# An LSTM recurrence with a routed expert layer, rebuilt in units of 16 steps, with its weights split in the mixture stage

**Profiler page.** How to read it: one execution, slowest core, us unless ns; L and a number is a source line. 1 busy time by engine, 2 the same in 40 slices (tenths; PEclk the granted TensorE clock), 3 DMA queues, 4 the chain that set the end, 5 groups by cost and what they waited for, 6 DMA issues and landing times. The chain is left out here.

```text
span 2987.3 us, 83760 instructions
## 1 busy us (share of the span) xinstructions
PE 2697.1 (90%) x27862; PEld 2088.7 (70%) x27862; DVE 2053.5 (69%) x6915; ACT 1412.0 (47%) x4046; POOL 717.8 (24%) x1892
## 2 busy tenths in 40 slices
PE   3999999899999999999999765788989898989887
PEld 2788888678888888888888544555555555555553
DVE  7666666566667666666767466777777777777775
ACT  2554555455555555555555533334443434343331
POOL 2000000022222222222222155333333333333331
PEclk7999999999999999999999855666666666665557
DMA  4333333265555554655555300000000000000000
GB/s 145 124 127 120 112 113 120 79 225 183 167 164 196 183 162 160 204 174 162 180 183 176 102 1 0 3 4 4 4 4 4 4 4 4 4 4 4 5 4 9
DMA packets 128870, 270.41 MB, mean 91 GB/s; under 512 B 17755, under 2 KB 46683, under 8 KB 122427
## 3 DMA queue, kind: packets, MB, share of 16 engines
q1 hardware_dynamic: 125756, 254.86, 26.3%
q0 software_dynamic: 1152, 8.39, 0.7%
q10 hardware_dynamic: 1888, 6.30, 0.6%
HBM read 173.03 MB, written 96.47 MB: 90 GB/s over the span
## 5 line engine op out<-in xcount | busy, mean ns | idle before, releaser
L889 POOL TENSOR_TENSOR prob<-prob,rinv 128x512 f32<-128x512 f32 x256 | 259.9, 1042 | 825.4 <-DVE rinv L935 823.7
L1328 ACT ACTIVATE forget<-f_ps 128x16 f32<-128x16 f32 x512 | 94.8, 185 | 559.8 <-DVE f_ps L1525 559.5
L1412 POOL COPY hist<-hs 128x32 f16 x512 | 168.6, 329 | 702.8 <-DVE hs L1540 702.8
L1180 PE MATMUL f_ps<-hs,whl 128*128 128x8 f16 x2048 | 136.1, 172 | 157.4 <-DVE hs L1536 154.3
L825 ACT ACTIVATE prob<-prob,nmax 128x512 f32<-128x512 f32 x256 | 184.5, 721 | 164.3 <-DVE nmax L927 164.3
L1180 PEld LDWEIGHTS f_ps<-hs,whl 128*128 128x128 f16 x2048 | 94.4, 105 | 190.5 <-DVE hs L1536 189.2
L1249 PE MATMUL ffn_ps<-weh,hist 128*128 128x512 f16 x512 | 223.3, 538 | 0.0
L942 DVE COPY dist<-dist_ps 128x320 f32<-128x320 f32 x256 | 124.9, 488 | 120.5 <-PE dist_ps L645 120.5
L1337 ACT ACTIVATE tc<-cells 128x16 f32<-128x16 f32 x512 | 114.2, 223 | 180.3 <-DVE cells L1533 180.3
L1533 DVE TENSOR_TENSOR_SCAN cells<-steps 128x48 f32<-128x48 f32 x512 | 161.6, 316 | 52.7
L1536 DVE TENSOR_TENSOR hs<-out_gate,tc 128x16 f16<-128x16 f32 x512 | 90.6, 177 | 148.3 <-ACT tc L1337 148.3
(11 more groups left out here) (235 smaller groups left out, 8215.4 us busy)
## 6 DMA issues: line engine op xcount, KB each, us to landing
skew<-dist SPq DMA_DIRECT2D x256, 320.0 KB, 2.8
prob<-skew SPq DMA_DIRECT2D x256, 256.0 KB, 2.8
raw<-in_w_dram SPq DMA_DIRECT2D x48, 1024.0 KB, 5.1
part<-context SPq DMA_DIRECT2D x34, 1024.0 KB, 5.5
context<-split POOLq DMA_DIRECT2D x8, 1024.0 KB, 4.9
x_raw<-in_xT_dram SPq DMA_DIRECT2D x8, 512.0 KB, 5.7
x<-in_xT_dram ACTq DMA_DIRECT2D x4, 1024.0 KB, 9.5
raw_w<-in_wqkvo_dram SPq DMA_DIRECT2D x4, 1024.0 KB, 7.0
```

The lines of the kernel that those rows point to most:

```text
L889: pool.tensor_tensor(prob[:, i, :], prob[:, i, :], rinv[:, i:i + 1].to_broadcast([P, L]), ALU.mult).then_inc(prob_done, 1)
L1180: pe.matmul(bank[:, (g - g0) * 2 * B:(g - g0) * 2 * B + B], whl[:, k, g * P:(g + 1) * P], hs[:, slot, k, 0:B], start=False, stop=False, sk ...
L1412: pool.tensor_copy(dst.rearrange("p (s k b) t -> p s k (b t)", s=2, k=KD), hs[:, (i + 1) % 4, :, :].rearrange("p k (s b) -> p s k b", s=2) ...
```

**Old kernel.**

| what | value |
|---|---|
| time, median of 3 runs | 2989.24 us (2988.91 to 2990.45) |
| profiled execution, its own time | 2989.06 us |
| its span | 2987.3 us |
| busy share of the span: TensorE, VectorE, ScalarE, POOL | 90%, 69%, 47%, 24% |
| 0 to 1600 us: TensorE busy, granted clock | 1533.96 us, 0.98 |
| 0 to 1600 us: VectorE, POOL busy | 1076.19 us, 270.19 us |
| 1900 to 2840 us: TensorE busy, granted clock | 832.52 us of 940, 0.65 |
| 2800 to 2840 us: granted clock | 0.50 |

**Computes.**

```python
# x1 = x + attention(...), (8, 512, 256); h, c: (8, 256); Wx, Wh: (256, 1024)
for t in range(512):
    i, f, o, g = split(x1[:, t] @ Wx + h @ Wh + b)
    c = sigmoid(f) * c + sigmoid(i) * tanh(g)
    h = sigmoid(o) * tanh(c)
    hidden[:, t] = h
logits = hidden @ router_w + router_b            # 8 experts
e, gate = argmax(logits), max(softmax(logits))
out = x1 + gate * (hidden @ expert_w[e] + expert_b[e])
```

**Change tried.** The recurrence is divided in units of 16 steps, each one tile of 128 tokens (16 steps x 8 batch rows), and its loop turns over two units. The hidden states are written straight into a ring of 32 steps, from which the products of the next step, the router and the experts read them; the copy into a history is gone. The input share of the next unit is made in matmuls of 128 columns, four in each of steps 3 to 14, evicted by ScalarE and split by POOL a gate chunk at a time. The experts of the unit before are spread as two, two, two and one matmuls of 512 columns over each four steps; their weighted additions are one of 128 columns in every step in place of eight of 256. Router operations partly move into VectorE's wait for the tanh. After step 512 one tile is left. Gate weights are split by POOL in pieces of 512 columns during the mixture and stay in SBUF; expert weights are split there too, stored in DRAM in 16 bits, and loaded at the start of the recurrence.

The diff, cut to its core (the whole change replaces the recurrence function; the functions that it replaces stand above):

```diff
+            def split_chunk(raw, hi, lo, parts):
+                for a, z, up in parts:
+                    then(pool.tensor_scalar(raw[:, a:z], raw[:, a:z], up, None, ALU.mult))
+                then(pool.tensor_copy(hi, raw))
+                then(pool.tensor_tensor(lo, raw, hi, ALU.subtract))
...
+            def gate_chunk(n):
+                m, k, half = n // 4, n // 2 % 2, n % 2
+                cols = slice(CHUNK * half, CHUNK * (half + 1))
+                fetch(chunk[:, :], later.gate_sources[m][k * P:(k + 1) * P, cols])
+                hi, lo = later.gate_tiles[m]
+                split_chunk(chunk[:, :], hi[:, k, cols], lo[:, k, cols],
+                      ((0, 2 * P, UP), (2 * P, 4 * P, 2 * UP)) if half == 0 else ((0, CHUNK, UP),))
+            def expert_chunk(n):
+                k, cols = n // 4, slice(CHUNK * (n % 4), CHUNK * (n % 4 + 1))
+                fetch(chunk[:, :], later.expert_w[k * P:(k + 1) * P, cols])
+                pool.wait_ge(chunk_out, 16 * stores[0])
+                split_chunk(chunk[:, :], chunk16[:, 0, :], chunk16[:, 1, :], ((0, CHUNK, UP),))
+                for part in range(2):
+                    keep(later.experts16[part, k, :, cols], chunk16[:, part, :])
...
+            for b in range(B):
                 pool.wait_ge(split_done, b + 1)
-                pool.dma_start(context[bass.ds(b, 1)].rearrange("b p s k l -> p (b s k l)"),
-                               split[:, :, :, :].rearrange("p s k l -> p (s k l)").bitcast(F32)
-                               ).then_inc(context_out, 16)
+                pool.dma_start(context[b:b + 1].rearrange("b p s k l -> p (b s k l)"),
+                               split[:, :, :, :].rearrange("p s k l -> p (s k l)").bitcast(F32)).then_inc(context_out, 16)
                 pool.wait_ge(context_out, 16 * b + 16)
                 pool.nop().then_inc(context_free, 1)
+                if b == 0:
+                    small_things()
+                if b < 4:
+                    gate_chunk(2 * b)
+                    gate_chunk(2 * b + 1)
+                elif b < 6:
+                    for n in range(4):
+                        expert_chunk(4 * (b - 4) + n)
+                elif b == 6:
+                    for n in range(4):
+                        row_chunk(n)
...
+        def turns(eng, body):
+            body(0, first=True)
+            with eng.Fori(1, SUBS // 2 - 1) as u:
+                body(u)
+            body(SUBS // 2 - 1, last=True)
...
+        def share_step(n):
+            return 3 + n // 4
+        def x_of(sub):
...
+            with sp.Fori(0, SUBS // 2) as u:
+                for odd in range(2):
+                    m, par = 2 * u + odd, 1 - odd
+                    sp.wait_ge(acc_step, 16 * m + 24)
+                    dst = out[:, bass.ds(SB * m, SB), :].rearrange("b t d -> t b d")
+                    sp.dma_start(dst, acc[:, par, :]).then_inc(out_sent[par], 16)
...
+            def share_term(sub, n):
+                c, n = divmod(n, 6)
+                bank = share_ps[c % 2]
+                if n == 0:
+                    if isinstance(sub, int) and sub == 0:
+                        if c > 1:
+                            pe.wait_ge(now_done, c - 1)
+                    else:
+                        pe.wait_ge(share_done, GC * (sub - 1) + c + 1)
+                    if c == 0:
+                        pe.wait_ge(xs_done, sub + 1)
+                w, x, k = [(w, x, k) for w, x in ((wxh, xs_h), (wxh, xs_l), (wxl, xs_h)) for k in range(KD)][n]
+                mm = pe.matmul(bank[:, 0:SB * B], w[:, k, P * c:P * (c + 1)],
+                               x[:, k, :, :].rearrange("p t b -> p (t b)"), start=(n == 0), stop=(n == 5))
+                if n == 5:
                     mm.then_inc(share_full, 1)
...
+            def hidden(par, part, k):
+                return hs[:, k, part, (1 - par) * SB * B:(2 - par) * SB * B]
...
+            def expert_pair(m, par, p, a, z):
+                bank, cols = ffn_ps[p % 2], slice(2 * D * p, 2 * D * (p + 1))
                 for n in range(a, z):
                     if n == 0:
+                        pe.wait_ge(acc_step, 16 * m + 4 * p + 4)
                         pe.matmul(bank[:, :], ones2[:, :], rows[:, cols], start=True, stop=False)
                         continue
                     part, w, k = [(part, w, k) for part, w in ((0, weh), (1, weh), (0, wel)) for k in range(KD)][n - 1]
+                    mm = pe.matmul(bank[:, :], hidden(par, part, k), w[:, k, cols], start=False, stop=(n == 6))
                     if n == 6:
                         mm.then_inc(ffn_full, 1)
...
+            def side(sub, par, i, routing, sharing):
+                m = sub - 1
+                if routing and i == 0:
+                    if isinstance(sub, int) and sub == 1:
+                        pe.wait_ge(experts_in, 48)
+                    route(m, par)
                 if routing and i == 1:
+                    turn_x1(m)
+                if routing:
+                    expert_pair(m, par, i // 4, 2 * (i % 4), min(2 * (i % 4) + 2, 7))
+                if sharing:
+                    for n in range(6 * GC):
+                        if share_step(n) == i:
+                            share_term(sub + 1, n)
...
+            def step(sub, par, i, routing, sharing):
+                T, slot = SB * sub + i, (SB * par + i - 1) % RING
+                if i == 0:
+                    pe.wait_ge(now_done, GC * sub + GC)
+                pe.wait_ge(f_done, T + 1)
+                put_share(par, i, f_ps, 0, 2)
+                pe.wait_ge(update_ready, 2 * T + 2)
+                put_share(par, i, gi_ps, 2, 6)
+                pe.wait_ge(hi_ready, T + 1)
+                low_products(f_ps, slot, 0, 2)
+                low_products(gi_ps, slot, 2, 6)
+                pe.wait_ge(lo_ready, T + 1)
+                high_products(f_ps, slot, 0, 2).then_inc(f_full, 1)
+                high_products(gi_ps, slot, 2, 6).then_inc(gi_full, 1)
+                pe.wait_ge(o_done, T + 1)
+                put_share(par, i, o_ps, 6, 8)
+                low_products(o_ps, slot, 6, 8)
+                high_products(o_ps, slot, 6, 8).then_inc(o_full, 1)
+                side(sub, par, i, routing, sharing)
+            def body(u, first=False, last=False):
+                for par in range(2):
+                    for i in range(SB):
+                        step(2 * u + par, par, i, not (first and par == 0), not (last and par == 1))
...
+            for n in range(6 * GC):
+                share_term(0, n)
+            turns(pe, body)
+            pe.wait_ge(lo_ready, L + 1)
+            for i in range(SB):
+                side(SUBS, 0, i, True, False)
...
+            def take_share(sub, c):
+                act.wait_ge(share_full, GC * sub + c + 1)
+                act.wait_ge(now_done, GC * sub + c - 1)
+                act.activation(share[:, c % 2, :], share_ps[c % 2][:, 0:SB * B], ACT.Identity,
+                               bias=gbias[:, c:c + 1]).then_inc(share_done, 1)
+            def side(u, par, i, routing, sharing):
+                sub = 2 * u + par
+                m = sub - 1
+                if routing and i == 1:
+                    act.wait_ge(xt_full, m + 1)
+                    act.wait_ge(out_sent[par], 16 * (u - 1 + par) + 16)
+                    act.copy(acc[:, par, :], rx_ps[:, 0:D]).then_inc(acc_init, 1)
+                if routing and i == 1:
+                    act.wait_ge(gate_step, GATE_STEPS * m + 3)
                     act.activation(sig_p[:, :], zexp[:, :], ACT.Sigmoid).then_inc(sig_done, 1)
                     act.activation(sig_n[:, :], zexp[:, :], ACT.Sigmoid, scale=-1.0).then_inc(sig_done, 1)
...
+            act.copy(xs_h[:, :, :, :], x_of(0)).then_inc(xs_hi_done, 1)
+            for c in range(GC):
+                act.wait_ge(share_full, c + 1)
+                act.activation(now[:, 0, :, c, 0:B], share_ps[c % 2][:, 0:SB * B].rearrange("p (t b) -> p t b", b=B),
+                               ACT.Identity, bias=gbias[:, c:c + 1]).then_inc(now_hi_done, 1)
+            turns(act, body)
...
+            def split_share(sub, c, par):
+                when(share_done, GC * (sub - 1) + c + 3)
+                src = share[:, c % 2, :].rearrange("p (t b) -> p t b", b=B)
+                pool.tensor_copy(now[:, par, :, c, 0:B], src).then_inc(now_hi_done, 1)
+                when(now_hi_done, GC * sub + c + 1)
+                pool.tensor_tensor(now[:, par, :, c, B:2 * B], src, now[:, par, :, c, 0:B], ALU.subtract
                                    ).then_inc(now_done, 1)
...
+            def jobs(sub, par, i, routing, sharing):
+                m = sub - 1
+                if routing and i == 0:
+                    if not (isinstance(m, int) and m == 0):
+                        when(xt_full, m)
+                    pool.tensor_copy(xt[:, :, :, :], x_of(m)).then_inc(xt_done, 1)
+                if sharing and i == 1:
```

(223 more changed lines are left out.)

429 lines of the change are left out of this document (122 added, 307 removed).

**Predicted.** Steps with three 512-column side matmuls were taken as bound by TensorE, lighter ones by the TensorE, VectorE, ScalarE loop, in about the same time. 2989 - 17 - 30 - 32 - 22 + 3 = 2891 us, range 2850 to 2926.

**Outcome.** The edit saved 1.7% of the run time.

The changed kernel takes 2936.84 us (median; 2934.27 to 2940.16) against 2989.07 us, a ratio of 0.9826 with a 95% interval of 0.9809 to 0.9843. It is 52 us faster; 98 us had been forecast, and the time lies outside the range.

What follows compares the result with a forecast made beforehand.

Steps and rivals of the forecast that it cites:

- The preparation at the start of the stage: Before the recurrence: splitting weights and making shares takes 25 us; a unit of 16 steps needs about 8, saving 17.
- The first 64 steps, free of POOL's splitting of the experts: First block of the recurrence: without POOL splitting experts beside it, 64 steps at about 0.5 us less save 30 us.
- One tile instead of four after the last step: After the last tanh: 46 us follow for four tiles, one tile needs about 14, saving 32 us.
- Even portions: Recurrence steps: TensorE and the loop stay balanced near 2.30 us; 0.05 us over some 450 steps saves 22 us.
- The strongest way to the other side: Side matmuls of 128 columns cost nearly 0.2 us each, adding about 95 us: 3005 us; slower given chance 0.04.
- Splitting the weights in the mixture: Mixture: POOL's splitting can slow VectorE, which is not the bound there; 3 us allowed as a cost.

**Why the prediction was wrong: right about the ends, blind to what a loop turn of 32 steps costs.**

**The main cause.** The change doubled the loop body from 16 to 32 steps, and at each branch back to its head TensorE and VectorE, each for itself and at the same time, stand still; a step that takes 2.18 us takes about 4.8 there. Thirteen turns cost 35.6 us, summed over the profile. The prediction had no term for this. With the body written out seven times on both engines, nothing else changed, one such gap was left, and the kernel took 2908 us in place of 2937; written out twice, six gaps and 2918 us. With TensorE's body alone written out twice, the 13 gaps and the time (2936 us) stayed, because VectorE's stall was there at every turn: its queue stood 2.9 us at the branch. And in the kernel before, a TensorE loop body of 32 in place of 16 steps, with the same work, cost 23 us. Completing the input share two steps earlier changed nothing (2935 us), so it is not POOL's hand-over of a unit that makes the gap.

The profiles also show what the longer body brings with it. Between 2000 and 2800 us the kernel before moves two DMA packets of the kind "instruction"; the changed one moves 128 of 16 KB on one queue and 53 of 8 KB on another. With TensorE's body alone lengthened in the kernel before, 116 came on the first queue and none on the second, so the first is TensorE's. The kernel with the body written out seven times still moves 114 and 37, but has one gap: so loading code costs nothing visible where it runs straight on, and the engine stands still where a branch goes back to code that has to be loaded again.

The Trainium skill, "Runtime: NRT & Kernel Launch", section "Instruction fetch mechanics", says that instructions are fetched in order in blocks of 256 into a small memory (2,048 instructions for TensorE, 512 for most others), and that a taken branch whose target is outside the two-block window held there stops the engine until the target has been fetched. The traces agree on TensorE with the size of the memory: 16 steps of the kernel before are about 1,216 matmuls and weight loads (1,216 and 1,215 in 75 us, two turns), nothing is loaded again, and the step over their turn takes 2.4 us, near the average of 2.35; 32 steps of the changed one are about 2,500 (1,253 matmuls and 1,251 loads in 75 us), and TensorE idles 3.4 us at the turn. With a window of two such blocks, 512 instructions, the body of 16 steps would have had to be loaded again too; there the measurement decides. How much of VectorE's body fits cannot be counted in the same way, as waits and semaphore instructions are not in the profile's counts (about 303 operations in 75 us).

**The preparation at the start of the stage: 17 us forecast, 17.0 measured.** From the first split of x1 to the first tanh it fell from 27.2 to 10.2 us. The forecast had 25 and 8, as it ended the stretch at a sigmoid some 2 us ahead of the tanh.

**The first 64 steps, free of POOL's splitting of the experts: 30 us forecast, 27.7 measured,** from 175.7 to 148.0 us. The last of them holds one gap worth 2.5 us; without it the term would have been 30. The cell update fell from 670 to 257 ns. The size was partly luck: the forecast's own steps, 2.6 to 2.75 us before and 2.30 after, give 0.30 to 0.45 us a step and 19 to 29 us, not the 0.5 that it used. Measured were 2.75 before and, without the gap, 2.27 after.

**One tile instead of four after the last step: 32 us forecast, 32.2 measured,** from 46.5 to 14.3 us. The 14 us for one tile stood there without a working; a quarter of 46.5 would have been 12.

**Even portions: 22 us forecast, a loss measured; this is the step that failed.** The prediction said that TensorE's side work and the loop would stay balanced near 2.30 us a step. It put what a turn of the longer loop costs at nothing. From step 65 to the last tanh the kernel lost 22.2 - 6.0 = 16.2 us. Leaving the gaps out, the steps were nearly as forecast: steps 65 to 448 hold 12 gaps worth 33.1 us, and (922.7 - 33.1) / 384 = 2.32 us. They took 900.5 / 384 = 2.345 us before, including five block starts of 3.8 us. So evenness was worth about 11 us in this stretch and 6 in the last 64 steps, 17 of the 22 forecast, and the turns took twice that back. The strongest way to the other side that the prediction named, matmuls of 128 columns at nearly 0.2 us each, did not come: four of them took 0.43 us in the chain, no more than one of 512 at the same clock. The granted clock was 0.60 from 1900 to 2840 us against 0.65 before; in both kernels most of it runs at 1.2 GHz. The lower clock is not what was lost: with one gap left it was 0.59, and the kernel took 2908 us.

What is left above 2.3 us stands at a few steps of each unit. From the tanh of the second step of a unit to that of the third 2.5 and 2.8 us pass in the two units of a turn: the chain of waits has the two transposes of x1 there, 0.68 us where other steps have 0.43 us of share matmuls, and in the second unit POOL's copy of x1, 0.61 us, ahead of them. Two other steps of a unit take about 2.6 us, and their cause was not looked for.

**Splitting the weights in the mixture: 3 us allowed, 8.1 measured.** VectorE's subtraction there rose from 688 to 773 ns on average, as feared, and that was harmless: from its first to its last instance 555.5 us passed, against 554.5. What counted was something else. The six small loads that moved in front of ScalarE's first gelu put its table load from 17.41 to 20.97 us. The row before, and the rows after (issues and first operation of ScalarE):

```profile
17.41 1.28 ACT L313 ACT_TABLE_LOAD   x1 [17.41 <-PE h_ps L275]
```

```profile
18.88 1.49 ACTq L309 DMA_DIRECT2D count<-in_count_dram  x1
20.40 0.46 ACTq L309 DMA_DIRECT2D rraw<-in_router_w_dram  x1
20.97 1.28 ACT L319 ACT_TABLE_LOAD   x1 [20.97 <-issue]
```

That delay of 3.6 us is handed on to the end of the mixture, whose last store is issued 3.7 us later than before. That the loads cause it is read from these rows; no run took them away. Another 3.5 us arise between the last store of the mixture and the first load of the attention (8.8 us apart in place of 5.3); what causes them was not tried and stays open. The remaining 0.8 us fall in the attention, whose time differs by more than that between profiles of the changed kernel's variants.

**The sum.** With the gaps taken out, 2936.8 - 35.6 = 2901 us by the profile, 10 us from the forecast and inside its range. By the runs a little less comes back: taking away 12 gaps gave 28.7 us, not 33, and the kernel with one gap left, 2908 us, is inside the range too. The other terms that were off, the mixture by 5 us and evenness by 5 us, would not have taken the time out of it.

**What to carry to other kernels.**

Before a loop body is written out further, count its instructions on every engine, and look in the profile before for DMA packets of the kind "instruction": the body of 16 steps loaded none while it turned, and turned for nothing, the one of 32 steps loaded its code again and paid 2.7 us at each turn, and written out seven times the same code paid it once. When one engine's stall is lifted and the time stays, look at the same spot again: here a second engine stood still behind the first, and only both together gave 19 and 29 us. And a term "this step runs at its balanced rate" is worth checking against the turn of its loop, where the trace before shows none of what the longer body will cost.

**What was not expected of the hardware.**

- At a branch back over 32 steps TensorE idles 2.8 to 4.8 us (13 gaps) and VectorE 2.8 to 2.9 us (two gaps read); straight code of 224 steps shows no such stop, nor do the entry into the loop and its exit (2.1 to 2.2 us for those steps).
- Straight code is loaded all the same, 114 packets of 16 KB on TensorE's queue in 800 us, without a visible cost; a loop over 16 steps loaded one in that time.
- Announcing TensorE's branch at the head of the turn left its idle time there at 2.8 to 3.6 us. VectorE's branch was not announced, and its stall alone holds the gap, so the run does not show what an announcement on both would do.
- Four matmuls of 128 columns cost 0.43 us beside the chain's other work, as much as one of 512 columns (0.43 us at 1.2 GHz), with a weight load each.
- ScalarE's first operation starts 3.6 us later with six more loads issued in a row ahead of it, 0.45 to 1.49 us each.
